# Three of every 32 row gathers replaced by one-hot products on TensorE, and tap products that read runs of four

**Profile.** One profiled execution on the slowest core, in us unless ns is written; L12 is line 12 of the kernel. 1 busy time (PEld: TensorE's weight loads), 2 busy tenths in 40 slices (PEclk: granted clock), 3 DMA queues, 4 the chain that ended last, 5 costly groups with the idle time before them and its releaser, 6 DMA issues.

```text
span 16280.4 us, 236296 instructions
## 1 busy us (share of the span) xinstructions
PE 11775.2 (72%) x80878; PEld 7327.7 (45%) x80878; DVE 9228.3 (57%) x16814; ACT 3687.9 (23%) x6319; POOL 12034.0 (74%) x12688
## 2 busy tenths in 40 slices
PE   6999999999566666666666666666666666666665
PEld 3555555555344444444434444444444444444443
DVE  7888887888444444444454444444444444444445
ACT  1222222222122222222212222222222222222221
POOL 6777777777677777777767777777767777777775
PEclk9888888888777777777777777777777777778777
DMA  2111111111111111111111111111111111111111
GB/s 47 23 23 23 23 23 22 23 23 22 36 18 18 18 18 18 18 18 18 20 24 18 18 18 18 18 18 18 18 23 21 18 18 18 18 18 18 18 18 25
DMA packets 824995, 336.51 MB, mean 21 GB/s; under 512 B 513307, under 2 KB 815336, under 8 KB 824552
## 3 DMA queue, kind: packets, MB, share of 16 engines
q0 software_dynamic: 408128, 224.68, 10.4%
q1 hardware_dynamic: 346248, 78.93, 2.3%
q10 hardware_dynamic: 70560, 32.14, 0.7%
HBM read 292.09 MB, written 42.68 MB: 21 GB/s over the span
## 4 chain that ended last, share of the span: by engine, by line
POOL 63%; issue 23%; PE 8%; DVE 4%; DMA 1%; POOLq 0%; ACT 0%; DVEq 0%; SPq 0%; ACTq 0%
POOL xg L452 63%; PE ps L1216 3%; PE ps L1233 2%; PE ps L1205 1%; DVE big L885 1%; PE ps L1197 1%; DMA xg<-in_x,idx 1%; DVE big L846 0%; DVE big L702 0%; DVE big L851 0%; PE ps L1294 0%; DVE big L882 0%; DVE R L799 0%; DVE big L854 0%; DVE big L849 0%
## 5 line engine op out<-in xcount | busy, mean ns | idle before, releaser
L452 POOL DMA_INDIRECT xg<-x_rows,idx x9408 | 8879.6, 944 | 2970.5 <-issue 2865.8
L1314 PE MATMUL ps<-big 128*128 128x256 f32 x18816 | 5671.8, 454 | 1368.2 <-DVE big L1028 1243.8
L1314 PEld LDWEIGHTS ps<-big 128*128 128x128 f32 x18816 | 4007.2, 224 | 2856.1 <-issue 2265.8
L1028 DVE TENSOR_TENSOR big<-ps,xg 128x512 f32<-128x512 f32 x2352 | 1612.6, 686 | 5879.0 <-DMA xg<-x_rows,idx 5879.0
L638 ACT COPY big<-ps 128x512 f32<-128x512 f32 x4704 | 2756.9, 586 | 8781.6 <-PE ps L1314 8778.7
L1327 PE MATMUL ps<-big,w_taps 128*32 128x128 f32 x37632 | 2491.8, 394 | 2586.3 <-DVEq L1036 2586.3
L452 POOL DMA_INDIRECT xg<-in_x,idx x3136 | 3012.6, 961 | 1038.2 <-issue 958.5
L1022 DVE TENSOR_TENSOR big<-ps,onehot 128x1024 f32<-128x1024 f32 x2352 | 2860.1, 1216 | 106.0 <-DVE last L803 68.0
L1327 PEld LDWEIGHTS ps<-big,w_taps 128*32 128x32 f32 x37632 | 1109.5, 123 | 3788.9 <-DVEq L1036 2782.7
L1216 PE MATMUL ps<-w,big 65*128 65x256 f32 x6272 | 1901.6, 434 | 132.4 <-DVE big L885 131.8
L1216 PEld LDWEIGHTS ps<-w,big 65*128 65x128 f32 x6272 | 1251.8, 215 | 896.8 <-issue 543.6
(11 more groups left out here) (110 smaller groups left out, 3467.0 us busy)
## 6 DMA issues: line engine op xcount, KB each, us to landing
xg<-x_rows,idx POOLq DMA_INDIRECT x9408
xg<-in_x,idx POOLq DMA_INDIRECT x3136
agg_rows<-rts ACTq DMA_DIRECT2D x392, 64.0 KB
meta<-in_coord_t SPq DMA_DIRECT2D x294, 48.0 KB
big<-in_rad SPq DMA_DIRECT2D x196, 64.0 KB
idx<-in_src_t SPq DMA_DIRECT2D x784, 8.0 KB
meta<-meta_items SPq DMA_DIRECT2D x392, 32.0 KB
meta<-in_sh_t SPq DMA_DIRECT2D x98, 64.0 KB
```

The lines of the kernel that those rows point to most:

```text
L452: return nc.gpsimd.indirect_dma_start(out=dst_tile, out_offset=None, in_=table, in_offset=bass.IndirectOffsetOnAxis(ap=index, axis=0))
L1028: v.tensor_tensor(xm[:, ring], hat[:, its, 0, :].unsqueeze(3).to_broadcast([P, 4, GROUP, CH]), xg[:, its, :].unsqueeze(2).to_broadcast([P, ...
L1314: tr = nc.tensor.matmul(ps[:, bank, 256 * h:256 * h + 256], xm[:, r].rearrange("p a c -> p (a c)"), bm[:, r].rearrange("p s k -> p (s k)") ...
```

**Timings so far.**

- median of 3 runs: 16276.61 us (16273.74 to 16279.56)
- profiled execution: its time, its span: 16282.57 us, 16280.4 us
- busy: PE, VectorE, ScalarE, Pool: 11775.2, 9228.3, 3687.9, 12034.0 us
- chain that ended last: Pool, issue, PE, VectorE: 63%, 23%, 8%, 4%
- its largest line: L452, gathers, 63%
- mean granted clock of TensorE: 0.806
- 1,000 us of stage L1 (from 6000 us): PE, VectorE, ScalarE, Pool busy: 676.06, 485.71, 241.04, 755.96 us, clock 0.79
- VectorE's basis values of a step (L993 to L1013), start to start of the first L1022: 6019.02 to 6023.28 us

**Computes.**

```python
# per edge: x of its source node, 64 taps of a trilinear basis, summed by destination node
z = jnp.einsum('nc,kco->nko', x, W)                 # W: 64 x 32 x 32
for s in range(8):
    msg = msg + basis[:, s, None] * z[src, wi[:, s]]
agg = segment_sum(msg, dst) / clip(cnt, 1.0)
x = bn(leaky(agg + x @ R + b) + x)
```

**Patch.** In the three L1 layers, on the narrow path, the last item of each of the quarters 1, 2 and 3 is no longer gathered by Pool. Instead the source's window of 128 x 16 nodes is split in `row` (src >> 4, compared with the 7 x 128 rows of `xw`) and `col` (src & 15). VectorE makes a one-hot `row_hot` (128 x 896) for each such item, TensorE multiplies it by the seven blocks of `xw` into one PSUM bank (7 products of 128 x 512), and VectorE multiplies the result by a one-hot of the column and reduces it over 16 to the item's 32 channels. A small DMA per step spreads the rows' numbers over the partitions. Besides, `bm` and `S` are laid out with the slot innermost, so that the tap products read runs of four neighbouring floats, where before every element lay 256 bytes from the last; and they are issued four taps at a time after chunks 4 to 7, not two at a time after each of the 8 chunks.

```diff
+PICKS = (1, 2, 3)
+PICK = 7
-        S, at = part(0, (2, STEP, J, 16))
-        bm, at = part(at, (16, J, 16))
+        S, at = part(0, (2, STEP, 16, J))
+        bm, at = part(at, (16, 16, J))
 # sync engine, once a step
+            def load_picks(n1, i):
+                if path.picks:
+                    if due(n1):
+                        sp.wait_ge(row_hot_ready, PK * n1)
+                    sp.dma_start(row_of[:].rearrange("p k e -> p (k e)"), pick_rows[ds(i, 1), :]
+                                 .to_broadcast([P, PK * P])).then_inc(row_loaded, 16)
 # Pool, gather_sources
                     for r in range(QUART):
                         s = QUART * q + r
+                        if q in skip and r == PICK:
+                            continue
                         gather(xg[:, s, :], table, idx[:, s:s + 1]).then_inc(x_in[q], 16)
 # VectorE, l1_step
+                    v.tensor_tensor(col_hot[:], ..., ALU.is_equal).then_inc(col_hot_ready, 1)
+                    dve.wait_ge(row_loaded, 16 * (n1 + 1))
                 for ch in range(8):
                     its = slice(4 * ch, 4 * ch + 4)
+                    if ch % 2 == 0 and ch // 2 < len(path.picks):
+                        k = ch // 2
+                        v.tensor_tensor(row_hot[:, k], row_of[:, k, :].unsqueeze(1).to_broadcast([P, WB, P]),
+                                        rows_ps.unsqueeze(2).to_broadcast([P, WB, P]), ALU.is_equal
+                                        ).then_inc(row_hot_ready, 1)
...
-                    dve.wait_ge(x_in[ch // 2], 16 * QUART * (n + 1))
+                    dve.wait_ge(x_in[ch // 2], arrived1(path, ch // 2, n1 + 1))
+                    if ch % 2 and ch // 2 in path.picks:
+                        k = path.picks.index(ch // 2)
+                        dve.wait_ge(pick_done, PK * n1 + k + 1)
+                        v.tensor_tensor(picked[:], ps[:, 6, :].rearrange("p (j c) -> p j c", c=CH),
+                                        col_hot[:, k, :].unsqueeze(2).to_broadcast([P, J, CH]), ALU.mult
+                                        ).then_inc(pick_out, 1)
+                        dve.wait_ge(pick_out, PK * n1 + k + 1)
+                        v.tensor_reduce(xg[:, QUART * (ch // 2) + PICK, :], picked[:].rearrange("p j c -> p c j"),
+                                        AX.X, ALU.add).then_inc(pick_sum, 1)
+                        dve.wait_ge(pick_sum, PK * n1 + k + 1)
 # TensorE
+            def pick_rows_of(l, i, k):
+                n1 = l * STEPS + i
+                pe.wait_ge(row_hot_ready, PK * n1 + k + 1)
+                if due(PK * n1 + k):
+                    pe.wait_ge(pick_out, PK * n1 + k)
+                if k == 0:
+                    before = 0 if isinstance(i, int) and i < 2 else i - 2
+                    pe.wait_ge(rt_out, (l + 1) * STEPS + before)
+                for b in range(WB):
+                    tr = nc.tensor.matmul(ps[:, 6, :], row_hot[:, k, b, :], xw[:, b, :], start=(b == 0), stop=(b == WB - 1))
+                tr.then_inc(pick_done, 1)
...
-                for k in (2 * part8, 2 * part8 + 1):
+                for k in range(4 * part4, 4 * part4 + 4):
                     for j in range(GROUP):
                         tr = nc.tensor.matmul(ps[CH * j:CH * j + CH, 7, 0:P], w_taps[:, l, k, :],
-                                              S[:, par, :, j:j + GROUP * (NG - 1) + 1:GROUP, k],
+                                              S[:, par, :, k, NG * j:NG * j + NG],
                                               start=(k == 0), stop=(k == TAPS // 4 - 1), tile_position=(0, CH * j))
             def l1_step(l, i, par, with_taps, with_totals):
                 for ch in range(8):
                     item_sums(l, i, ch)
-                    if with_taps:
-                        tap_products(l, i - 1, 1 - par, ch)
+                    if ch % 2 == 0 and ch // 2 < len(path.picks):
+                        pick_rows_of(l, i, ch // 2)
+                    if with_taps and ch >= 4:
+                        tap_products(l, i - 1, 1 - par, ch - 4)
                 if with_totals:
+                    if path.picks:
+                        pe.wait_ge(pick_out, PK * (l * STEPS + i + 1))
                     transpose_totals((l + 1) * STEPS + i - 2, 1, 6, 0)
```

More of the change, by code:

```diff
@@ L44 @@
 BANK = 512
-Path = namedtuple("Path", "narrow items steps blocks")
+Path = namedtuple("Path", "narrow items steps blocks picks")
 def sizes(nodes, edges):
@@ L56, in path @@
         steps = -(-items // STEP)
-        return Path(narrow, items, steps, -(-steps * STEP // P))
+        return Path(narrow, items, steps, -(-steps * STEP // P), PICKS if narrow else ())
     return tiles, -(-windows // P), path(True, tiles + 1), path(False, tiles + windows)
@@ L87, in graph_kernel @@
     x_rows = dram("x_rows", [WB * P * J, CH], F32)
+    pick_rows = dram("pick_rows", [NARROW.steps, len(PICKS) * P], F32)
     ctx = ExitStack()
@@ L117, in graph_kernel @@
         w_taps = sb("w_taps", [P, LAYERS, TAPS // 4, CH])
+        PK = len(PICKS)
+        assert NARROW.steps <= P
+        pick_col = sb("pick_col", [P, NARROW.steps, PK])
+        pick_row = sb("pick_row", [P, PK * P])
+        row_of = sb("row_of", [P, PK, P])
+        row_hot = sb("row_hot", [P, PK, WB, P])
+        col_hot = sb("col_hot", [P, PK, J])
+        picked = sb("picked", [P, J, CH])
         tile_of = sb("tile_of", [P, NB])
@@ L223, in graph_kernel @@
         ids_ps = ps[:, 4, 15 * STEP:15 * STEP + J]
+        rows_ps = ps[:, 4, 15 * STEP + J:15 * STEP + J + WB]
         near = ps[:, 5, 0:12 * STEP]
@@ L258, in graph_kernel @@
         sum_ready, sum_done, root_in, root_out = sem("sum_ready"), sem("sum_done"), sem("root_in"), sem("root_out")
+        pick_in, pick_ready, pick_stored = sem("pick_in"), sem("pick_ready"), sem("pick_stored")
+        row_loaded, row_hot_ready, col_hot_ready = sem("row_loaded"), sem("row_hot_ready"), sem("col_hot_ready")
+        pick_done, pick_out, pick_sum = sem("pick_done"), sem("pick_out"), sem("pick_sum")
         x_ready, x_stored, out_ready, out_stored = (sem("x_ready"), sem("x_stored"), sem("out_ready"),
@@ L270, in rows0, with arrived0, arrived1 @@
             return 2 * 16 * path.steps
+        def arrived0(n):
+            return 16 * QUART * n
+        def arrived1(path, q, n1):
+            return arrived0(path.steps) + 16 * (QUART - (q in path.picks)) * n1
         def pairs_end(path):
@@ L291, in sync_program @@
                 sp.dma_start(win_before[0:path.blocks].bitcast(I32), a["first_before"]).then_inc(tables_in, 16)
+                sp.dma_start(pick_row[0:STEPS, :].bitcast(I32), a["pick_src"]).then_inc(pick_in, 16)
+                sp.dma_start(pick_col[:].bitcast(I32), a["pick_src_t"]).then_inc(pick_in, 16)
             else:
@@ L328, in sync_program, with load_indices @@
             rad_table = a["rad"] if path.narrow else rad_items
-            def load_indices(n, i):
+            def load_indices(i, before):
                 for half in range(2):
                     for q in (2 * half, 2 * half + 1):
-                        if due(n):
-                            sp.wait_ge(x_in[q], 16 * QUART * n)
+                        if due(before(q)):
+                            sp.wait_ge(x_in[q], before(q))
                     sp.sem_inc(loads_go, 1)
@@ L392, in sync_program @@
             load_radials(0, 0)
-            load_indices(0, 0)
+            load_indices(0, lambda q: 0)
             load_radials(0, 1)
@@ L399, in sync_program @@
                 store_runs()
+                sp.wait_ge(pick_ready, 2)
+                sp.dma_start(pick_rows[0:STEPS, :], pick_row[0:STEPS, :]).then_inc(pick_stored, 16)
+                sp.wait_ge(pick_stored, 16)
             with sp.Fori(1, STEPS) as i:
                 load_radials(i, 0)
-                load_indices(i, i)
+                load_indices(i, lambda q: arrived0(i))
                 load_radials(i, 1)
@@ L421, in sync_program @@
                     load_meta(base + i, i, coord_table, 0, 3)
-                    load_indices(base + i, i)
+                    load_indices(i, lambda q: arrived1(path, q, l * STEPS + i))
+                    load_picks(l * STEPS + i, i)
                 with sp.Fori(2, STEPS) as i:
                     load_meta(base + i, i, coord_table, 0, 3)
-                    load_indices(base + i, i)
+                    load_indices(i, lambda q: arrived1(path, q, l * STEPS + i))
+                    load_picks(l * STEPS + i, i)
                     load_carry(base + i - 2, i - 2)
@@ L472, in pool_program, with gather_sources @@
                     gather_block(b)
-            def gather_sources(table, n, group_free):
+            def gather_sources(table, n, group_free, skip=()):
                 for q in range(4):
@@ L511, in pool_program @@
                 gather_sources(x_rows, (l + 1) * STEPS,
-                               lambda q: pool.wait_ge(xm_ready[2 * q + 1], l * STEPS) if l else None)
```

(70 more changed lines are left out.)

**Predicted.** TensorE was taken as the limit at 39.2 us a step, the step at 39.3 us instead of 40.0; over 294 steps 206 us gained, less some 25 us, gives 16090 us, 8 times in 10 between 15800 and 16650 us.

**Effect.** The kernel now needs 4.4% less time.

The changed kernel takes 15563.2 us (median of 8 runs, 15552.32 to 15571.74) against 16281.19 us before in the same comparison (8 runs, 16268.6 to 16298.99): 718 us less, ratio 0.9559, 95% interval 0.9548 to 0.9569. The profiled execution has a span of 15569.4 us and a mean granted clock of 0.957, where it was 0.806.

A forecast was written before the change was run, and what follows sets the result against it.

The forecast's parts named there:

- TensorE's own work: In a step of the L1 layers, item sums, one-hot products, taps and transpose on TensorE: 39.2 us, the new limit.
- the loop through VectorE: Five chunks and three picks on TensorE (28.8 us), then VectorE's work up to the next step's `xm`: 38.6 us in all.
- Pool's gathers set the step: In the L1 layers: 1.25 us a gather, 40.0 us for 32; three fewer free 3.7 us, Pool alone would need 36.2 us.
- The 21 one-hot products: On TensorE for the three replaced items of a step: 0.91 us each back to back, 19.1 us a step.
- The item sums: On TensorE at full clock: 1.93 us for a chunk of four, 15.5 us a step.
- The forecast step of 39.3 us: Step of the L1 layers after the change, instead of 40.0 us: 206 us gained over 294 steps.
- The 25 us deducted for the ends of the layers: Some 25 us taken off the gain, since TensorE's backlog is worked off at the end of each layer.
- the full clock: TensorE, at 0.50 after each wait of several us for gathers, should stay at 1.00 without such waits.
- the halved taps: Tap products on TensorE: 31 ns for 128 contiguous columns against 61 ns strided, so 4.3 us a step, before 7.9 us.
- The strongest rival: Taps stay at 7.9 us, column tiles and weight loads setting their rate: step 42.8 us, about 17100 us; no chance of its own.

**Why the prediction was wrong.**

The time was forecast at 16090 us, between 15800 and 16650 us; 15563.2 us was measured. The direction was right, and so was the reason for the gain. Wrong was the step that summed up the new limit: TensorE's own work was put at 39.2 us a step and called the limit. It measures 36.8 us, and the limit is the loop through VectorE, at 37.5 us.

In what follows a pick is one item that Pool no longer gathers: seven products with a one-hot on TensorE, then a product and a reduction on VectorE.

**The main cause, and right: Pool's gathers set the step, and fewer of them give it back.** A gather costs Pool 1.25 us, 32 make the 40.0 us of a step before. With three replaced, Pool would need 36.2 us, and the step fell to 37.5 us, where the loop through VectorE stands: 2.4 us in each of 294 steps are 711 of the 718 us. Shown by putting all 32 gathers back with all else kept (16268.9 us, the old time within 0.1%), and by replacing only two (15532.8 us, with Pool again 64% of the chain that ended last).

**Wrong: the length of the new limit.** TensorE's work was put at 39.2 us a step and the loop through VectorE at 38.6 us; they are 36.8 and 37.5 us. Two terms of TensorE's sum were 1.0 us too long each. The 21 one-hot products were taken at 0.91 us, 19.1 us a step; they take 18.1 us, 6.01 us for seven in a row or 0.86 us each. The item sums were taken at 1.93 us a chunk, 15.5 us; they take 14.5 us, since two chunks in a row need 3.45 us and one ahead of a pick 1.83 us. The rest is small: taps 4.3 us for 4.1 us, transpose 0.3 us for 0.17 us.

The two large terms were too long for one reason. The rows that the forecast used showed short runs of one kind of product between runs of other kinds, and I read what such a change of kind costs as a cost of each product. The rows of after give it as 0.1 us for a chunk ahead of a pick and 0.2 us for one ahead of taps (1.83 and 1.92 us against 1.73 us in a pair). Leaving out the taps between two chunks took that 0.2 us off: 3.65 us for both. The trace before had a long run too, at the end of a layer, that I didn't use:

```profile
8110.31 7.16 PE L1327 MATMUL ps<-big,w_taps 128*32 128x128 f32 x128
```

These 128 strided taps take 56 ns each, where in runs of sixteen they took 61 ns, again 0.1 us a run.

The forecast step of 39.3 us against 37.5 us is 1.77 x 294 = 520 us, nearly all of the miss of 527 us. The 25 us deducted for the ends of the layers did not show; the 40.0 us taken for the 39.95 us of a step before offset some 15 us of them.

**Right: the full clock.** It was forecast to stay at 1.00 once TensorE no longer waits several us for gathers. Its mean over 1,000 us of the layers went from 0.79 to 1.00, that is, TensorE now runs at 2.4 GHz throughout them, where it spent part of each step at 1.2 GHz. With two picks only, waits of up to 3.9 us for gathers come back and the mean is 0.94. At 1.2 GHz a chunk took 3.5 us for 1.9 us (run with the taps after every chunk), so I estimate that the picks' 18 us would have come to some 33 us and would not have fitted.

**Right: the halved taps, and that all hangs on them.** A contiguous tap instruction was forecast at 31 ns, from other column-tiled products of 512 contiguous columns, against 61 ns for a strided one; it takes 32 ns. The strongest rival was that taps stay dear, since column tiles and weight loads might set their rate rather than the stride. With the old layout put back under the picks, tiles and weight loads the same, 32 tap instructions take 1.86 instead of 1.01 us and the kernel 16332.7 us, 0.3% above the time before: the stride sets their rate. The Trainium skill, on its page "SBUF — State Buffer", in the section "Door 1: The DMA port swizzle", says that SBUF has lines of 16 bytes and that reads at full rate need at least two hits in a line. The trace agrees as far as it goes: 58 ns an instruction for reads 256 bytes apart, 32 ns for runs of four floats, as little as contiguous reads cost before (31 ns). No run here tries a distance between these, so the length of a line is not shown. That failure was priced at 17100 us; it came out less since TensorE's other work takes 32.8 us a step where 34.9 us were forecast, and strided taps four at a time 7.4 us for 7.9 us.

**Half right: the loop through VectorE.** It runs from the first chunk to the last pick on TensorE, then through VectorE's work on that pick and the next step's basis values to the next first chunk. It was named, at 28.8 us on TensorE and 9.5 us plus some waits on VectorE; it has 26.8 and 10.7 us. VectorE's product, reduction and `xm` on the last pick were put at 2 us and take 2.5 us, of which the reduction alone 1.04 us, and there is idle time on VectorE (0.54 us before the next step's first instruction). I took TensorE's own work to be the longer one. Taking 1.0 us of it away (a quarter of the taps left out) left the time at 15573.6 us and only lengthened its wait, from 0.54 to 1.73 us; taking VectorE's two instructions on the last pick away gave 15334.9 us. So the loop is what bounds the changed kernel.

I overlooked a part of it. From the start of `xm` to the next step's first instruction (6037.12 to 6038.36 us) the profile's chain runs through VectorE's queue: the turn of its loop, then nine recorded waits at L1041 and L1042, 0.10 us apart, from 6037.51 us on. The kernel has sixteen waits there, one for each `bm` and `xm` of the step before. They stand in the loop that sets the step; what fewer of them would bring no run shows.

**Missed: what the order of the taps does.** The prediction gave it no term. Taps after every chunk, as before, cost 2828 us (18391.2 us): the first taps wait for a scan on VectorE that stands behind the first pick, and behind both waits of the step (2.27 and 3.52 us) the clock is at 0.50, for about 7 us in all. Issued in the second half, the taps come when that scan is long done.

**What to carry to other kernels.**

When one engine sets the pace and another idles, trade work between them until the paces meet, and compute where they meet: here three replaced gathers ended at 37.5 us, set by the other side, and two at 37.4 us, set by Pool, so the third bought nothing. To price a product on TensorE, take it from a long run of its own kind, and count separately the 0.1 to 0.2 us that each change of kind costs here. When two limits come out within some per cent, follow the loop of waits once round. Work that can be moved off it (here the taps, past the last pick) is free as long as the loop stays the longer side; put back inside, the same work was added to the loop (2.3 us), and a further wait and a lower clock came with it.

**What the runs showed of the hardware.**

- A column-tiled product whose moving operand is read 256 bytes apart from SBUF takes 1.86 us for 32 instructions of 128 columns, one that reads runs of four floats 1.01 us.
- A change from one kind of product to another costs 0.1 to 0.2 us: a chunk ahead of taps takes 1.92 us and one ahead of a pick 1.83 us, of two in a row each takes 1.73 us.
- With one wait of 1.73 us in a step of 37.5 us (one group of taps left out) the granted clock was 1.00 in the mean of 1,000 us. In the run with taps after every chunk, where TensorE waited 2.27 us before chunk 0 and 3.52 us before the first taps, the clock stood at 0.50 for some 3.5 us behind either wait.
- Pool's gathers keep their 0.94 us, and 1.25 us from one to the next, with VectorE busy 73% of the time and 49% before.
- Waits cost VectorE's queue time: nine of them in a row, recorded at 0.05 us each, follow one another every 0.10 us in the chain that sets the step.
